# The order of two kinds of loads on SyncE's queue in the second hop of a graph network

## What was changed

In hop two the load of the next block's x is issued after the block's fourth load of destinations, and no longer between the third and the fourth. Its wait on `x1_made` and its transfer are the same.

```diff
             def hop2_block(k, q):
                 for g in range(GROUPS):
                     load_dst(1, k, q, g)
-                    if g == 2:
-                        load_x(*next_block(k, q))
+                load_x(*next_block(k, q))
                 if is_block(*last_block(k, q)):
                     store_x1(*last_block(k, q))
```

## The program it belongs to

```python
h = relu(layernorm(x))
support = h @ weight
h1 = spmm(dst, src, edge_weight, support)      # hop one
h2 = spmm(dst, src, edge_weight, h1)           # hop two
x = x + relu(hop_w[0] * h1 + hop_w[1] * h2 + h)
h = relu(layernorm(x))
agg = segment_sum(h[src], dst)
z = (1 + eps) * h + agg
z = elu(bn(z @ W1 + b1)); z = elu(bn(z @ W2 + b2)); z = elu(bn(z @ W3 + b3))
x = x + z @ W4 + b4
```

## The kernel as it stood

| What | Number |
|---|---|
| median of three runs | 3742.14 us (3741.8 to 3742.84) |
| the profiled execution | 3744.8 us, span 3743.3 us |
| hop one, first to last pick (L1450) | 549.5 to 1277.1 us, 196 picks |
| hop two, first to last pick (L1450) | 1302.4 to 2123.9 us, 196 picks |
| VectorE busy in 700 to 1300 us (hop one) | 516.34 of 600 us |
| VectorE busy in 1500 to 2100 us (hop two) | 501.18 of 600 us |
| TensorE's wait for fetched rows (L1990) in hop two | 11.5 us, 13 times |
| granted TensorE clock in the same two stretches | 0.98 and 0.99 |

### Profiler output for the unedited kernel

How to read it: one execution, slowest core, us unless ns; L and a number is a source line. 1 busy time by engine, 2 the same in 40 slices (tenths; PEclk the granted TensorE clock), 3 DMA queues, 4 the chain that set the end, 5 groups by cost and what they waited for, 6 DMA issues and landing times.

```text
span 3743.3 us, 80589 instructions
## 1 busy us (share of the span) xinstructions
PE 3058.0 (82%) x19363; PEld 2659.9 (71%) x19363; DVE 2914.1 (78%) x8515; ACT 1569.9 (42%) x3434; POOL 1108.6 (30%) x1101
## 2 busy tenths in 40 slices
PE   4565638888888787777777699999999769989989
PEld 3334427787777676666666599999999658878877
DVE  5899988898888888888888877777777455558766
ACT  3100003333333443333333465656666335447656
POOL 1103326666666555555555400000000010000000
PEclk9798869999999899999999899999999879989999
DMA  4100005555555455444444400000000002233214
GB/s 125 36 1 1 2 22 149 141 148 142 151 142 141 122 142 139 132 138 133 136 135 131 111 2 2 1 2 1 2 1 1 23 9 105 95 128 106 95 53 126
DMA packets 187055, 306.06 MB, mean 82 GB/s; under 512 B 31343, under 2 KB 153460, under 8 KB 186740
## 3 DMA queue, kind: packets, MB, share of 16 engines
q1 hardware_dynamic: 139700, 174.57, 15.4%
q0 software_dynamic: 47040, 128.51, 12.6%
HBM read 251.44 MB, written 51.54 MB: 81 GB/s over the span
## 4 chain that ended last, share of the span: by engine, by line
PE 41%; DVE 10%; issue 6%; DMA 5%; DVEq 2%; ACT 1%; SPq 1%; POOL 0%; ACTq 0%; POOLq 0%
PE ps L2045 15%; PE ps L2018 6%; PE ps L2019 6%; PE ps L2020 6%; DMA work<-dst_rows 4%; PE ps L2033 4%; DVE work_r L1481 2%; DVE work L1473 2%; PE ps L2159 2%; PE ps L1969 1%; DVE work_r L1462 1%; DVE work_r L1451 1%; DVE big_r L1593 1%; PE ps L1990 1%; DMA work<-far_table,work 1%
## 5 line engine op out<-in xcount | busy, mean ns | idle before, releaser
L819 POOL DMA_INDIRECT work<-far_table,work x980 | 969.9, 990 | 650.3 <-PE ps L1990 375.7
L1969 PE MATMUL ps<-big_r,work_r 128*128 128x256 f32 x4116 | 849.6, 328 | 200.2 <-DVE work_r L1451 200.2
L946 ACT ACTIVATE work_r<-ps,edge_buf 128x256 fp32r<-128x256 f32 x1078 | 509.7, 473 | 903.0 <-PE ps L1969 887.2
L1969 PEld LDWEIGHTS ps<-big_r,work_r 128*128 128x128 f32 x4116 | 633.2, 192 | 288.9 <-DVE work_r L1451 124.3
L2045 PE MATMUL ps<-work_r,big_r 128*128 128x256 f32 x4900 | 740.5, 303 | 6.4 <-ACT work_r L1028 6.4
L1990 PE MATMUL ps<-work 128*128 128x256 f32 x1960 | 602.3, 389 | 103.7 <-DMA work<-far_table,work 96.6
L2045 PEld LDWEIGHTS ps<-work_r,big_r 128*128 128x128 f32 x4900 | 676.0, 193 | 8.4 <-issue 8.2
L1028 ACT CAST work_r<-ps 128x256 fp32r<-128x256 f32 x1225 | 454.4, 373 | 306.9 <-PE ps L2033 303.2
L1481 DVE SCALAR_TENSOR_TENSOR work_r<-ps,edge_buf,work_r 128x256 fp32r<-128x256 f32 x1078 | 515.2, 478 | 6.7 <-ACT work_r L946 1.8
L1634 DVE TENSOR_SCALAR work_h<-iota,edge_buf 128x128 bf16<-128x128 bf16 x1225 | 312.0, 255 | 194.6 <-PE ps L2033 154.5
L1990 PEld LDWEIGHTS ps<-work 128*128 128x128 f32 x1960 | 301.0, 190 | 132.7 <-DVE work L1473 59.9
(11 more groups left out here) (218 smaller groups left out, 4152.0 us busy)
## 6 DMA issues: line engine op xcount, KB each, us to landing
work<-dst_rows SPq DMA_DIRECT2D x294, 192.0 KB
z_dram<-sum_b SPq DMA_DIRECT2D x24, 964.0 KB, 4.1
sum_b<-z_dram SPq DMA_DIRECT2D x24, 964.0 KB, 5.2
work<-far_table,work POOLq DMA_INDIRECT x980
work<-dst_rows SPq DMA_DIRECT2D x98, 128.0 KB
far_table<-sum_b SPq DMA_DIRECT2D x50, 128.0 KB, 2.6
w<-x SPq DMA_DIRECT2D x49, 128.0 KB
x_dram<-w_hi SPq DMA_DIRECT2D x49, 128.0 KB, 3.4
```

Source lines behind the costliest of these rows:

```text
L819: pool.indirect_dma_start(fetched[s], None, far_table[h], bass.IndirectOffsetOnAxis(row_i[q % 2][:, m:m + 1], 0)).then_inc(rows_in[s], 16)
L946: act.activation(msgs[s][:, 0:D], bank(s, D), ACT.Copy, scale=column(w_tab, BY_PE[p], k, q)).then_inc(hi_made, 1)
L1969: mm = pe.matmul(bank(s, D), pick[g % 2][b][:, j * P:(j + 1) * P], halves_r[:, 2 * J + b, x, :], start=(b, x) == of[0], stop=(b, x) == of[-1])
```

## Measured

Faster: a run takes 1.7% less time than it did.

The kernel after takes 3681.42 us (median of 3 runs, 3676.62 to 3682.05) against 3742.14 before: a ratio of 0.9834, 95% interval 0.9811 to 0.9856. That is 60.7 us faster. The profiled execution has a span of 3675.1 us, at the low end of these runs. Lines after L646 stand one lower in the kernel after, so L1449 and L1450 are the picks, L1508 raises `x1_made`, and L1968 and L1989 are TensorE's gathers and its sums of fetched rows.

What follows compares the result with a forecast made beforehand. VectorE was taken to set hop two's pace (busy 501.18 of 600 us), held up by late destination lists. Between gains of 34 us (hop one's idle time) and 67 (all waits gone) it took 52: 3690 us, range 3668 to 3716.

Steps and rivals of the forecast that it cites:

- The fourth list comes some 6 us earlier and is there when it is wanted.: Hop two: fourth list issued once the second group's picks are made, ending VectorE's waits of 67.2 us in 47 pieces.
- Moving the load of x behind costs nothing.: Hop two: x is only wanted a block later; store and next first list come at the same time or sooner.
- The ceiling is 67 us, and part of it comes back, 15 us.: Hop two: removing all list waits gains 67 us; fetches catching up return part, so 52 us is taken.
- hop one's limit, the fetched rows: Hop two might wait for fetched rows like hop one, 78.5 us against 11.5, leaving a gain of 34 us.
- Hop one's idle time on VectorE: About 101 us idle in hop one against about 135 in hop two; falling to it gains 34 us.
- In hop one nothing holds the lists.: Hop one taken as free of held lists, with 78.5 us of waits for fetched rows.
- The fear that the fourth list would cross the third: Hop two, DMA engines: third list waited for instead, rows late, 67 us more, 3809 us; slower by over 0.2%: 0.03.
- the lateness on the wait alone: Hop two, SyncE's queue: fourth list stands behind x's wait for x1_made, issued at 1919.62, costing about 1.4 us a block.

## Looking back

### Why the prediction was right, and what it mis-sized

The main cause: on SyncE's queue the fourth list of destinations of a hop-two block stood behind a wait for `x1_made`, the semaphore that VectorE raises only in the middle of the block. So the list came late, and VectorE waited for it at its seventh cell, 67.2 us over the hop. The change takes the list out from behind that wait, these waits fall to none, and hop two becomes 60.8 us shorter, as the kernel does (60.7 us). VectorE's busy time in hop two stayed at 693 us, so the gain is idle time, 128.5 us before and 67.7 after. Two runs show it is the wait. With only the wait put back and the load of x left behind the list, 45.6 us of the waits came back and the ratio to the kernel before was 0.9953. With the load of x in its old place, but with four buffers for x so that its wait was long satisfied, no wait for lists was left and the ratio was 0.9832, against 0.9834 for the change.

- "The fourth list comes some 6 us earlier and is there when it is wanted." Right: it had been issued 1.2 us after the start of VectorE's instruction that raises `x1_made`, and is now issued 5.1 us ahead of it, 6.3 us earlier in the block. VectorE compares the list (its "pick") 8.2 us after the issue, without a wait.
- "Moving the load of x behind costs nothing." Right: VectorE and ScalarE show no wait for x, and the kernel with x issued early gains nothing over the change (0.9832 against 0.9834).
- "The ceiling is 67 us, and part of it comes back, 15 us." The direction was right, and the part that comes back was sized too large: the time forecast was 3690 us, a gain of 52, and 60.7 came. Of the 67.2 us about 6 came back. VectorE's waits for TensorE show where most of it lies: at its picks they rose from 0.4 to 8.2 us, and at two other lines of its cells from 2.9 to 8.5, while idle time at the picks that ends with nothing the profile shows fell from 33.2 to 25.1 (7.8 + 5.6 - 8.1 = 5.3 us).
- The step that failed is the one behind that size: that hop two might fall back to hop one's limit, the fetched rows, for which TensorE waited 78.5 us in hop one, and would then gain only 34 us. In hop two that wait rose only from 11.5 to 26.6 us. Hop one's idle time on VectorE, which the prediction put at 101 us (over the whole hop it is 96), was no floor: hop two now has 67.7. The forecast was the middle between this 34 and the ceiling of 67, which would be 50.5 and not 52. A middle of two bounds does not work out how much comes back, so that 60.7 fell inside the range is in part luck. Why fetches are less of a limit in hop two was not tried. VectorE's work takes 14.1 us a block there and 12.9 in hop one, for the same ten fetches, so they have more time; that is one reading and no more.
- "In hop one nothing holds the lists." Not so: over the 700 us of hop one in which TensorE waited 78.5 us for rows, VectorE waited 14.7 us for lists before the change (the line below), and 19.6 after it. So hop one's idle time holds waits of the same kind.

```profile
DVE work_r L1450 <- DMA work<-dst_rows: 14.7, 26, 1.1
```

- The fear that the fourth list would cross the third, so that the third is waited for instead, did not come true: no wait for any list is left in hop two.

The Trainium skill, in "Perfetto Trace Analysis", section "DMA Instruction — HWDGE (DVE, Sync)", says that the sequencer waits for the semaphores of a DMA instruction before it generates descriptors, and is free for the next instruction only after that, and that the data's movement is not in the profiled window. This case's traces agree: before the change the issue of x at 1919.05 and that of the list at 1919.62 take 0.33 us each in the records, and VectorE's pick of that list started only at 1923.56, after a wait for it; with the wait alone put back the list starts its issue 0.73 us after the start of the VectorE instruction that raises the semaphore (1922.64 to 1923.37).

### What to carry to other kernels

A queue that issues loads in program order, as SyncE's does here, makes every load wait for the waits of those ahead of it (67.2 us of VectorE's time in one hop); so put a load whose buffer comes free early, and which is wanted soon, ahead of one that waits for a late event and is wanted a block later. Find such a place by comparing, in the timeline, when a late load was issued with when its own buffer came free: a gap, and another load's issue right before it, is the sign. More buffers for the load that waits had the same effect here (four in place of two, ratio 0.9832), if there is room for them.

### What the runs showed that had not been expected

The prediction had put the lateness on the wait alone. Yet with the wait kept ahead of the list and only the load of x moved behind it, VectorE's waits for lists fell from 67.2 to 45.6 us and the kernel became 0.47% faster (ratio 0.9953, 0.9936 to 0.997): one issue on the queue, between the late wait and the list, was worth 0.45 us a block. The list's own way from issue to pick was as long as before, 3.44 and 3.47 us on average, so it was not the transfer of x beside it.

Hop two, with the same fetches and more work than hop one, now has VectorE busy for a larger share of its time than hop one has (91% and 87%).

And hop one shows the same sign as hop two did. Its waits for lists are all at the first list of the next block, which stands on the queue behind the store of the last block's h1, and that store waits for VectorE. Before the change this list was issued about 0.6 us behind the store and 2.8 us after the picks that free its buffer. No run moved that store, so what it would give is not shown; the waits it could end were 14.7 us in 700 us of hop one.
